# Decoder layer: the first element of a following layer is normalised and turned inside the layer in front of it

### What does this kernel compute?

```python
def layer(x, ctx, mask, ...):                       # x, ctx: (8, 512, 512) f32, 16 heads of 32
    x = x + self_attention(layernorm(x), ...)       # causal softmax branch and a second, linear branch, one output projection
    x = x + cross_attention(layernorm(x), ctx, ctx, mask, Wq, bq, Wk, bk, Wv, bv, Wo, bo)
    x = x + feed_forward(layernorm(x), w_gate, w_up, w_down)      # int32 weights / 127, hidden 1536
    return x

def cross_attention(q, k, v, mask, ...):
    qh, kh, vh = heads(q @ Wq + bq), heads(k @ Wk + bk), heads(v @ Wv + bv)
    scores = where(mask == 0, -1e9, qh @ kh.T / sqrt(32))
    return merge(softmax(scores) @ vh) @ Wo + bo

def feed_forward(x, w_gate, w_up, w_down):
    return (silu(x @ w_gate.T / 127) * (x @ w_up.T / 127)) @ w_down.T / 127
```

### Which lines change?

Self attention now loads the first element of x1 back in its last element, normalises, turns and splits it in groups 1 and 2, as it does for an element of its own, and in its tail it loads and splits the query and key weights of cross attention into the place of its own, and loads the first element of the context. Cross attention normalises, turns and splits the first element of x2 in its last element in the same way. The tiles that are handed on are allocated outside the layers. At its start cross attention turns and projects only; the value and output weights are loaded and split there, and the first value projection moves behind the first three query score products. Feed forward begins with its weights and loads the first two elements of x2 behind the first two chunks of weights. Waits that counted from element 0 count from element 1. The core of the diff:

```diff
@@ self_attention, tiles @@
-        wh = {n: a.sb(f"w_{n}_hi", [P, KT, DIM], F32R) for n in w_names}
-        wl = {n: a.sb(f"w_{n}_lo", [P, KT, DIM], F32R) for n in w_names}
-        rows = a.sb("rows", [P, TT, DIM])
-        v = a.sb("v", [P, TT, DIM])
+        own = {n: (a.sb(f"w_{n}_hi", [P, KT, DIM], F32R), a.sb(f"w_{n}_lo", [P, KT, DIM], F32R)) for n in ("k2", "proj")}
+        wh = {"q": carried["wq_hi"], "k": carried["wk_hi"], "k2": own["k2"][0], "proj": own["proj"][0]}
+        wl = {"q": carried["wq_lo"], "k": carried["wk_lo"], "k2": own["k2"][1], "proj": own["proj"][1]}
+        rows, v, xh, xl = (carried[n] for n in ("rows", "v", "xh", "xl"))
         e = a.sb("e", [P, TT, DIM])
-        xh = a.sb("xh", [P, KT, SEQ], F32R)
-        xl = a.sb("xl", [P, KT, SEQ], F32R)
...
@@ self_attention, order of the work banks @@
-            fill = PROJ_TURNS if (b, g) == (0, 0) else OUTS if g == 1 and b > 0 else X_TURNS if g == 2 and b < BATCH - 1 else []
+            fill = PROJ_TURNS if (b, g) == (0, 0) else OUTS if g == 1 and b > 0 else X_TURNS if g == 2 else []
...
@@ self_attention, sync @@
+                def load_next_w(i):
+                    sp.dma_start(rows[:, :, :], (Wq, Wk)[i].rearrange("(k p) o -> p k o", p=P)).then_inc(s["next_w_loaded"], DMA)
...
@@ self_attention, sync, batch @@
-                            if not last:
-                                sp.dma_start(rows[:, :, :], element(x_v, b + 1)).then_inc(s["rows_loaded"], DMA)
+                            if last:
+                                sp.wait_ge(s["res_stored"], DMA * TT)
+                            sp.dma_start(rows[:, :, :], x1_v[0] if last else element(x_v, b + 1)).then_inc(s["rows_loaded"], DMA)
...
@@ self_attention, sync, batch and tail @@
                             load_res(b)
+                            if last:
+                                filled(sp, use(b, 2, X_TURNS[KT - 1]))
+                                load_next_w(0)
 
                 elements(sp, batch)
+                sp.wait_ge(s["next_w_lo"], 1)
+                load_next_w(1)
+                sp.wait_ge(s["pv_done"], TT * GROUPS * BATCH)
+                sp.wait_ge(s["shifted"], SHIFTS * DMA * BATCH)
+                sp.dma_start(v[:, :, :], carried["ctx"]).then_inc(s["next_c_loaded"], DMA)
                 for t in range(TT):
                     store(BATCH - 1, t)
                 sp.wait_ge(s["res_stored"], DMA * TT * BATCH)
+                sp.wait_ge(s["next_c_loaded"], DMA)
...
@@ self_attention, gpsimd, batch (the same for moments, variances, normalise, turn_x, high_x, low_x) @@
-                        if g == 1 and not last:
+                        if g == 1:
                             norm(b + 1)
...
@@ self_attention, scalar @@
+                def high_next_w(i):
+                    act.wait_ge(s["next_w_loaded"], DMA * (i + 1))
+                    act.activation(wh[w_names[i]][:, :, :], rows[:, :, :], ACT.Copy).then_inc(s["next_w_hi"], 1)
...
+                        if g == GROUPS - 1 and last:
+                            high_next_w(0)
 
                 elements(act, batch)
                 tail, end = (BATCH - 1, GROUPS - 1), (BATCH, 0)
                 keep_ka(*tail, end)
                 keep_far(*tail, end)
                 high_z(*tail)
...
@@ self_attention, vector @@
+                def low_next_w(i):
+                    n = w_names[i]
+                    dve.wait_ge(s["next_w_hi"], i + 1)
+                    dve.tensor_tensor(wl[n][:, :, :], rows[:, :, :], wh[n][:, :, :].bitcast(F32), ALU.subtract).then_inc(s["next_w_lo"], 1)
...
                 make_e(*tail, end)
                 for h in range(GROUP):
                     mask_near(*tail, h, end)
+                low_next_w(0)
                 add_ma(*tail)
                 low_z(*tail)
+                low_next_w(1)
                 for t in range(TT):
                     add_out(BATCH - 1, t)
...
@@ cross_attention, tiles @@
+        own_names = ("wv", "wo")
+        wh = {n: a.sb(n + "_hi", [P, KT, DIM], F32R) for n in own_names}
+        wl = {n: a.sb(n + "_lo", [P, KT, DIM], F32R) for n in own_names}
+        for n in ("wq", "wk"):
+            wh[n], wl[n] = carried[n + "_hi"], carried[n + "_lo"]
+        rows, v_next, xh, xl = (carried[n] for n in ("rows", "v", "xh", "xl"))
...
@@ cross_attention, order of the work banks @@
-            return X_TURNS + C_TURNS if g == 2 and b < BATCH - 1 else []
+            return (X_TURNS + C_TURNS * (b < BATCH - 1)) if g == 2 else []
 
         def slot_uses(b, g):
             if (b, g) == (-1, 2):
-                return X_TURNS + C_TURNS[:2] + ["q"] + C_TURNS[2:]
+                return C_TURNS[:2] + ["q"] + C_TURNS[2:]
+            if (b, g) == (-1, 3):
+                return ["k", "q"] + VALUES[:3]
...
@@ cross_attention, sync @@
-                sp.dma_start(rows[:, :, :], x1_v[0]).then_inc(s["x_loaded"], DMA)
-                load_w(0)
-                sp.dma_start(v_next[:, :, :], ctx_v[0]).then_inc(s["c_loaded"], DMA)
-                load_w(1)
...
@@ cross_attention, sync @@
-                load_mask(0)
                 for col, src in ((bq_c, bq), (bk_c, bk)):
                     with nc.allow_non_contiguous_dma(reason="a bias column"):
                         sp.dma_start(col[:, :], src.rearrange("(g p) -> p g", p=P)).then_inc(s["b_loaded"], DMA)
+                load_mask(0)
+                load_w(0)
                 for b_b, src in ((bv_b, bv), (bo_b, bo)):
-                    sp.dma_start(b_b[:, :], src.rearrange("(o d) -> o d", o=1).to_broadcast([P, DIM])).then_inc(s["b_loaded"], DMA)
-                load_w(2)
-                load_w(3)
+                    sp.dma_start(b_b[:, :], src.rearrange("(o d) -> o d", o=1).to_broadcast([P, DIM])).then_inc(s["bv_loaded"], DMA)
+                load_w(1)
...
@@ cross_attention, sync, batch @@
+                            if not first:
+                                filled(sp, use_next(b, X_TURNS[-1]))
+                            if last:
+                                sp.wait_ge(s["res_stored"], DMA * TT)
+                            sp.dma_start(rows[:, :, :], x2_v[0] if last else element(x1_v, b + 1)).then_inc(s["x_loaded"], DMA)
                             if not last:
-                                filled(sp, use_next(b, X_TURNS[-1]))
-                                sp.dma_start(rows[:, :, :], element(x1_v, b + 1)).then_inc(s["x_loaded"], DMA)
                                 sp.wait_ge(s["v_kept"], TT * (b + 1))
...
@@ cross_attention, tensor @@
                 pe.wait_ge(s["const_made"], 2)
-                for k in range(KT):
-                    turn_x(0, k)
                 for k in (0, 1):
                     turn_c(0, k)
-                pe.wait_ge(s["w_lo"], 1)
                 project(0, 0, "q")
                 for k in (2, 3):
                     turn_c(0, k)
-                pe.wait_ge(s["w_lo"], 2)
                 project(0, 0, "k")
-                pe.wait_ge(s["w_lo"], 3)
-                project_v(0, 0, 0, 1)
                 project(0, 1, "q")
                 for n in range(STEPS):
                     query_scores(0, 0, n)
-                    if n in (4, 8):
+                    if n == 2:
+                        pe.wait_ge(s["w_lo"], 1)
+                    if n in (2, 6, 10):
                         project_v(0, n // 4, 0)
-                    if n in (6, 10):
-                        project_v(0, n // 4, 1)
-                pe.wait_ge(s["w_lo"], 4)
+                    if n in (4, 8, 12):
+                        project_v(0, n // 4 - 1, 1)
...
@@ cross_attention, scalar @@
-                high_w(0)
-                for k in range(KT):
-                    high_x(0, k)
                 high_c(0, 0)
                 high_c(0, 1)
-                high_w(1)
-                high_w(2)
-                act.wait_ge(s["b_loaded"], 4 * DMA)
+                act.wait_ge(s["b_loaded"], 2 * DMA)
                 keep_q(0, 0)
                 high_c(0, 2)
                 high_c(0, 3)
+                act.wait_ge(s["stacks_set"], 2)
                 high_q(0, 0)
+                high_w(0)
                 high_k(0, 0, 0, 1, 2, 3)
-                high_w(3)
+                high_w(1)
                 keep_q(0, 1)
                 high_q(0, 1)
...
@@ cross_attention, vector @@
-                moments(0)
-                dve.wait_ge(s["ln_stats"], TT)
-                variances(0)
-                normalise(0)
-                low_w(0)
-                for k in range(KT):
-                    low_x(0, k)
                 low_c(0, 0)
                 low_c(0, 1)
-                low_w(1)
                 mask_rows(0)
                 low_c(0, 2)
                 low_c(0, 3)
-                low_w(2)
+                dve.wait_ge(s["b_loaded"], 2 * DMA)
                 low_q(0, 0)
+                low_w(0)
                 low_k(0, 0)
-                low_w(3)
-                keep_values(0, 0)
                 for n in range(STEPS):
```

(91 more changed lines are left out.)

38 lines of the change are left out of this document (14 added, 24 removed).

### Where does the old version spend its time?

How to read it: one execution, slowest core, us unless ns; L and a number is a source line. 1 busy time by engine, 2 the same in 40 slices (tenths; PEclk the granted TensorE clock), 3 DMA queues, 4 the chain that set the end, 5 groups by cost and what they waited for, 6 DMA issues and landing times. The chain is left out here.

```text
span 2911.7 us, 43072 instructions
## 1 busy us (share of the span) xinstructions
PE 2648.5 (91%) x15344; PEld 1748.3 (60%) x15344; DVE 1853.2 (64%) x2680; ACT 1241.8 (43%) x2216; POOL 303.1 (10%) x465
## 2 busy tenths in 40 slices
PE   7999999999999997588999999999999689999999
PEld 5666666666666665444554555445554278888887
DVE  5776776676766765567777787878777363333332
ACT  4454544444444443245455555555555232222221
POOL 1111112121211111100010100001010000000000
PEclk8999999999999998689999999999999899999999
DMA  3111211111111111311112111111111230000000
GB/s 120 30 48 41 52 42 47 44 45 44 45 44 45 44 30 37 119 44 34 48 48 69 54 47 47 51 44 47 44 51 34 74 114 29 29 33 30 31 33 18
DMA packets 62726, 140.93 MB, mean 48 GB/s; under 512 B 9352, under 2 KB 10376, under 8 KB 57480
## 3 DMA queue, kind: packets, MB, share of 16 engines
q1 hardware_dynamic: 62592, 138.97, 16.1%
HBM read 71.05 MB, written 25.17 MB: 33 GB/s over the span
## 5 line engine op out<-in xcount | busy, mean ns | idle before, releaser
L1805 DVE TENSOR_REDUCE xa_negmax<-xa_p_query 128x1 f32<-128x512 f32 x512 | 343.3, 688 | 181.3 <-PE xa_p_query L1462 175.4
L1647 ACT ACTIVATE xa_prob<-xa_p_key,xa_m_scale 128x512 f32<-128x512 f32 x512 | 337.0, 686 | 192.3 <-PE xa_p_key L1448 185.3
L904 DVE TENSOR_REDUCE sa_negmax<-sa_p_query 128x1 f32<-128x384 f32 (+3 forms) x384 | 226.9, 599 | 221.5 <-PE sa_p_query L487 220.4
L1462 PE MATMUL xa_p_query<-xa_ks,xa_qs 97*128 97x512 f32 x512 | 226.7, 447 | 14.0 <-DVE xa_negmax L1805 10.7
L1448 PE MATMUL xa_p_key<-xa_qs,xa_ks 98*128 98x512 f32 x512 | 210.1, 441 | 31.2 <-ACT xa_prob L1647 27.8
L1462 PEld LDWEIGHTS xa_p_query<-xa_ks,xa_qs 97*128 97x128 f32 x512 | 96.5, 190 | 173.6 <-DVE xa_negmax L1805 130.2
L2236 DVE SCALAR_TENSOR_TENSOR ff_h<-ff_pu,ff_silu 128x512 f32<-128x512 f32 x96 | 66.4, 692 | 209.9 <-ACT ff_silu L2158 209.6
L2158 ACT ACTIVATE ff_silu<-ff_pg 128x512 f32<-128x512 f32 x96 | 57.3, 597 | 293.5 <-PE ff_pu L2108 293.5
L1448 PEld LDWEIGHTS xa_p_key<-xa_qs,xa_ks 98*128 98x128 f32 x512 | 96.9, 196 | 138.2 <-ACT xa_prob L1647 98.4
L1479 PE MATMUL xa_p_out<-xa_prob,xa_v 128*32 128x512 f32 x1024 | 142.7, 630 | 36.1 <-ACT xa_prob L1647 23.1
L479 PE MATMUL sa_p_query<-sa_ks,sa_qs 96*128 96x256 f32 (+2 forms) x512 | 168.1, 372 | 4.0 <-DMA sa_ks<-sa_ks 1.6
(11 more groups left out here) (225 smaller groups left out, 5802.0 us busy)
## 6 DMA issues: line engine op xcount, KB each, us to landing
sa_rows<-in_x SPq DMA_DIRECT2D x8, 1024.0 KB, 6.3
sa_qs<-sa_qs SPq DMA_DIRECT2D x32, 256.0 KB, 2.9
sa_ks<-sa_ks SPq DMA_DIRECT2D x32, 256.0 KB, 2.9
sa_res<-in_x SPq DMA_DIRECT2D x8, 1024.0 KB, 5.5
x<-sa_res SPq DMA_DIRECT2D x32, 256.0 KB, 3.3
xa_rows<-x SPq DMA_DIRECT2D x8, 1024.0 KB, 5.5
xa_v_next<-in_ctx SPq DMA_DIRECT2D x8, 1024.0 KB, 5.4
xa_qs<-xa_qs SPq DMA_DIRECT2D x32, 256.0 KB, 2.9
```

Of the source, the lines that this page charges most:

```text
L904: dve.tensor_reduce(dst, src, AX_X, ALU.max, negate=True).then_inc(s["max_made"], 1)
L1462: pe.matmul(p_query[:, n % 2, :], qs[0:MAX_ROW, slot, h, qt * P:(qt + 1) * P], ks[0:MAX_ROW, slot, h, :], start=True, stop=True).then_inc( ...
L1647: act.activation(prob[:, n % P_RING, :], p_key[:, n % 2, :], ACT.Exp, scale=m_scale[:, 0:1]).then_inc(s["exp_made"], 1)
L1805: dve.tensor_reduce(negmax[:, h, qt:qt + 1], p_query[:, n % 2, :], AX_X, ALU.max, negate=True)\
```

### How fast was the old version?

| what | value |
|---|---|
| median of three runs | 2915.2 us (2904.75 to 2917.59) |
| profiled execution, its own time | 2913.42 us |
| its span | 2911.7 us |
| TensorE, matmul | 2648.5 us busy, 91% |
| VectorE | 1853.2 us busy, 64% |
| ScalarE | 1241.8 us busy, 43% |
| DMA | 140.93 MB, mean 48 GB/s |

### Faster or slower?

Faster: a run takes 1.1% less time than it did.

The changed kernel takes 2881.14 us in the median of four runs (2875.09 to 2885.01), and the kernel before beside it 2913.28 us (2904.75 to 2917.59). The ratio is 0.9892, with a 95% interval of 0.9873 to 0.9912, which is 31.5 us less, between 25.6 and 37.0. The forecast was 2897 us, 18 us less, with a range that ended at 2883 us.

A forecast was written before the change was run, and what follows sets the result against it. The prediction took TensorE as the path, busy about 90%, but waiting on a load-to-weights chain when cross attention starts. Its terms, 20 + 4 - 6 = 18 us less, gave 2897 us, with a range of 2883 to 2909.

The forecast's parts named there:

- the start of cross attention: Start of cross attention: query projection 22.6 us earlier, scores nearly as much, value projection 2.8 us back; net about 20 us.
- its own term for that step: Start of cross attention: 2.6 us from the context turns to the query projection, taken from the kernel before.
- The price in the last elements: Last element of both attention layers: added normalising and turning, counted as 3 us a layer, 6 in all.
- The added work of VectorE: Last attention elements: VectorE work similar in size to 3.9 us of TensorE transposes, perhaps hidden in part.
- The split of the two weights: Tail of self attention: the split should hide there, where VectorE idles; no time was added for it.
- The start of feed forward: Start of feed forward: first gate product near 2340 instead of 2343.59, counted as 4 us, with 10 us at best.

### Why was the prediction right in its direction and too small?

The forecast was 18 us less, 2897 us; the changed kernel took 2881.14 us, 31.5 us less by the ratio (25.6 to 37.0). The direction was right, the size was not.

**The main cause is the start of cross attention, and the forecast named it.** It said that TensorE waited there for a chain of loading, normalising and splitting that the change takes away, that the query projection would come 22.6 us earlier and the first scores by nearly as much, and that the first value projection, now among the scores, would give 2.8 us back: 20 us net. Counted from the start of the layer, the query projection came after 2.9 us instead of 26.5, 23.6 us earlier, and the first scores after 21.9 us instead of 46.2, 24.3 us earlier. The stretch from them to the first maxima grew from 16.8 to 19.3 us; in two other kernels with the old start it took 15.3 us, so between 2.5 and 4.0 us were given back. The net is 20 to 22 us. With only this hand-over put in, the price in self attention included, the kernel took 2894.79 us against 2909.71 us, 15.7 us less (9.6 to 22.1), which is about half of the measured gain. One sum of the forecast doesn't come out, without effect on the rest: it put the projection 3.2 us behind the identity, though its own term for that step was 2.6 us; measured were 2.1.

**The price in the last elements was right for cross attention and too low for self attention.** The forecast was 3 us for each of the two layers. Cross attention paid 2.6 us. Self attention paid 3.4 us in the profiled pair, but there the last element of the kernel before ran at a granted clock of 0.98. Where the clock was 1.00, it took 102.8 us without the added work and 107.8 with it, so 5.0 us (windows, first the kernel before with two tiles moved by 32 bytes, then the changed kernel; after the length come the busy times of TensorE, its weight loads and VectorE):

```profile
1019.70:1122.50 102.80, 94.31 (x719) 64.81 (x717) 68.43 (x95) 45.65 (x93) 13.08 (x30) 1.00 0.17 47
1019.30:1127.10 107.80, 96.56 (x735) 66.59 (x733) 75.42 (x112) 48.04 (x97) 14.11 (x31) 1.00 0.22 63
```

Over all seven profiles this element took 102.8 to 104.4 us without the added work and 107.7 to 110.8 us with it, the two longest at clocks of 0.97 and 0.96. The added work of VectorE is 7.0 us there, not about the 3.9 us of the forecast. The split of the two weights did stay hidden in the tail, 61.8 us against 61.6.

**The start of feed forward was sized right.** The forecast took 4 us rather than 10, because the third weight chunk stands behind the first two and two loads of x2, and VectorE waits for it. The first gate product came 3.4 us earlier, and the trace shows VectorE idle for 4.35 us until that chunk was there. With only the hand-over into feed forward put in, it came 1.7 us earlier, with VectorE idle for 5.95 us.

**The step that failed: the loop of feed forward was left out of the sum, as if unchanged.** Its instructions were the same, but the change moved two of their operands: xh and xl, the high and the low part of the normalised and turned input, from which every gate and up product is made. Before, they started 32 bytes past a multiple of 64 bytes; as shared tiles they start at a multiple of 64. Gate and up products came every 226.7 ns instead of 233.3, which is 1.3 us in each of the last seven elements, and the stretch from the first gate product to the end fell from 568.1 to 559.9 us. With nothing but these two tiles moved by 32 bytes, the kernel before ran this stretch in 558.7 us and took 10.5 us less in all (4.1 to 16.9); with the shared tiles of the changed kernel moved by 32 bytes off the multiple of 64, the stretch was back at 568.2 us. This is the second cause, 8 to 9 us, and the forecast had no term for it. With one of 8 us its 2897 us would have been 2889 us, and its range of 2883 to 2909 us would have begun at 2875 us, below the 2881.14 us measured.

The Trainium skill, on its page "SBUF — State Buffer", section "Operand start alignment", says, as a rule of what is legal, that an operand must start at a multiple of its element size. The runs agree that a start 32 bytes past a multiple of 64 is legal, and measure what it costs here, 6.6 ns in each gate and up product of 512 columns.

**What the clock added, and what stays open.** By stretches, the effects are -24.3 and +2.5 to +4.0 at the start of cross attention, +3.4 to +5.0 and +2.6 in the last elements, -0.8 and -3.4 around the start of feed forward, -8.2 to -9.4 in its loop: 25 to 29 us less. The measured 31.5 us has an interval from 25.6 to 37.0 us. In the profiled pair 5.5 us more lie in the seven elements of cross attention whose work did not change. Over all seven profiles, with and without the change, these elements take 922.0 to 936.1 us, in the order of their granted clock: 922.0 and 925.5 us at 0.98, 925.9 to 931.1 us in four profiles at 0.97, and 936.1 us at 0.96. The two ends (windows, first the hand-over into feed forward alone, then the one into cross attention alone):

```profile
1247.20:2169.20 922.00, 848.06 (x4238) 462.16 (x4237) 704.97 (x985) 505.47 (x811) 82.12 (x62) 0.98 0.17 49
1231.40:2167.50 936.10, 863.70 (x4238) 465.23 (x4237) 707.47 (x988) 504.91 (x811) 81.85 (x62) 0.96 0.17 49
```

The same 4238 products keep TensorE busy for 15.6 us more in the second. So the 5.5 us of the pair go with the clock of the two executions, 0.97 before and 0.98 after, and not with the change. Why the clock fell more often in one execution than in another was not settled.

### What carries over to other kernels?

Before summing what a change removes, list the tiles whose address it moves, and see whether a TensorE operand of an untouched loop changes its start: here small tiles of 16 to 96 bytes ahead of the large ones cost 1.3 us in an element, and a filler of 32 bytes takes it away. Where layers follow one another, the start of each is a chain that the last element of the one in front can carry for a few microseconds of its own time, here 20 to 22 us for about 5. When the loads are reordered for it, look at which one the next conversion waits for, since it decides how much of the gain is kept.

### What did the runs show of the hardware that was not expected?

In the loop of feed forward, gate and up products of 128 x 128 by 512 columns of fp32r, issued back to back at the full granted clock (1.00, the level of 2.4 GHz), took 226.7 ns from start to start when both operands started at a multiple of 64 bytes, and 233.3 ns on average when the moving operand started 32 bytes past one. With the stationary operand 32 bytes past one, putting it at a multiple of 64 took 4.5 ns off each down product, by one profile. The start is not the whole of it: in self attention, with both operands at a multiple of 64, the products with the high part of the input moving had median lengths of 389 to 397 ns, against 389 ns in the loop of feed forward, and 395 ns there with that part 32 bytes past a multiple of 64. What makes that difference, and what happens with both operands off together or at other distances, was not tried.

The time of one kernel follows its mean granted clock from execution to execution. With only the hand-over into cross attention put in, ten executions lie between 2877.31 us at a mean clock of 0.976 and 2900.91 us at 0.966; 26 executions of the kernel before lie between 2898.95 us at 0.970 and 2917.73 us at 0.964.

The Trainium skill, on its page "TensorE: Matmul & The Clock Gate", section "Wait — 56ns, not 53.3ns?", gives 215.7 ns from start to start for back-to-back matmuls of 512 columns once the array is warm. The traces here show 226.7 ns at best for these fp32r products, with a weight load in front of each, and the measured figure is the one to use for them.
